# Attention scores of a fused graph network: from two float32r parts to three bf16 parts of q and k

**Profile.** One profiled execution on the slowest core, in us unless ns is written; L12 is line 12 of the kernel. 1 busy time (PEld: TensorE's weight loads), 2 busy tenths in 40 slices (PEclk: granted clock), 3 DMA queues, 4 the chain that ended last, 5 costly groups with the idle time before them and its releaser, 6 DMA issues. The chain is left out here.

```text
span 1198.3 us, 20375 instructions
## 1 busy us (share of the span) xinstructions
PE 1156.8 (97%) x6771; PEld 721.2 (60%) x6771; DVE 1037.4 (87%) x2919; ACT 788.6 (66%) x1653; POOL 288.0 (24%) x346
## 2 busy tenths in 40 slices
PE   8989999999999999999999999999999999999785
PEld 3546665766566565765666575666656566566453
DVE  5777899898999989899999989899998999997534
ACT  1536578595858759585867859585775958486522
POOL 3021231403132140313223140413214031412210
PEclk9989999999999999999999999999999999999999
DMA  7541514324151523324161432415152332200000
GB/s 180 158 103 27 141 36 103 75 62 91 56 111 36 124 54 88 89 58 84 37 141 37 100 78 63 90 53 114 37 124 54 83 86 58 59 1 10 1 9 9
DMA packets 30824, 87.57 MB, mean 73 GB/s; under 512 B 5120, under 2 KB 5632, under 8 KB 26624
## 3 DMA queue, kind: packets, MB, share of 16 engines
q1 hardware_dynamic: 25920, 68.97, 21.0%
q0 software_dynamic: 4608, 16.78, 8.5%
q10 hardware_dynamic: 192, 0.52, 0.2%
HBM read 77.60 MB, written 25.17 MB: 86 GB/s over the span
## 5 line engine op out<-in xcount | busy, mean ns | idle before, releaser
L1186 DVE CUSTOM_DVE_ANT_0 ring<-ring,barred 128x512 f32<-128x512 f32 x512 | 345.0, 707 | 31.0 <-PE ring L757 22.8
L1008 ACT ACTIVATE probs<-ring 128x512 f32<-128x512 f32 x512 | 275.8, 599 | 73.1 <-PE ring L781 59.1
L757 PE MATMUL ring<-k_pack,q_pack 65*128 65x512 f32 x512 | 222.7, 489 | 6.2 <-DMA k_pack<-bounce_k 3.6
L1193 DVE SCALAR_TENSOR_TENSOR probs<-barred,probs 128x2048 f32<-128x2048 bf16 x80 | 181.9, 2288 | 12.0 <-ACT probs L1008 11.6
L1413 POOL TENSOR_TENSOR spread_mid<-moments_mid,eps_tile 128x4 f32<-128x4 f32 x64 | 13.7, 214 | 573.8 <-DVE moments_mid L1208 573.8
L776 PE MATMUL ring<-q_pack,k_pack 66*128 66x512 f32 x320 | 135.0, 466 | 3.8 <-ACT probs L1008 3.1
L799 PE MATMUL C_bank<-probs,values 128*32 128x512 f32 x1024 | 127.3, 603 | 0.7 <-DVE probs L1193 0.7
L757 PEld LDWEIGHTS ring<-k_pack,q_pack 65*128 65x128 f32 x512 | 92.5, 192 | 54.4 <-issue 18.2
L1088 ACT ACTIVATE agg_T<-B_bank 128x512 f32<-128x512 f32 x64 | 38.1, 595 | 119.2 <-PE B_bank L894 119.2
L894 PE MATMUL B_bank<-is_rel,part_hi 128*128 128x512 f16 x256 | 97.8, 382 | 3.4 <-ACT agg_T L1088 3.2
L894 PE MATMUL B_bank<-is_rel,part_lo 128*128 128x512 f16 x256 | 97.8, 382 | 0.0
(11 more groups left out here) (164 smaller groups left out, 2237.6 us busy)
## 6 DMA issues: line engine op xcount, KB each, us to landing
q_pack<-bounce_q SPq DMA_DIRECT2D x62, 256.0 KB, 4.1
k_pack<-bounce_k SPq DMA_DIRECT2D x62, 256.0 KB, 5.7
codes<-adj POOLq DMA_DIRECT2D x16, 512.0 KB, 5.5
codesT<-adjT POOLq DMA_DIRECT2D x16, 512.0 KB, 5.3
bounce_k<-k_hi SPq DMA_DIRECT2D x16, 512.0 KB, 3.0
x_turned<-xT SPq DMA_DIRECT2D x16, 256.0 KB, 3.3
bounce_q<-q_hi SPq DMA_DIRECT2D x16, 256.0 KB, 3.5
bounce_q<-q_lo SPq DMA_DIRECT2D x16, 256.0 KB, 3.7
```

Source lines behind the costliest of these rows:

```text
L757: nc.tensor.matmul(bank_of(g, "S", n)[:, :], q_pack[0:ONE_ROW + 1, h, t * P:(t + 1) * P], k_pack[0:ONE_ROW + 1, h, :], start=True, stop=Tr ...
L1008: nc.scalar.activation(probs[slot % 4][:, j, :], bank_of(g, "T", n)[:, :], ACT.Exp, scale=SCALE).then_inc(exped, 1)
L1186: nc.vector.tensor_tensor_reduce(out=bank, in0=bank, in1=barred[p][:, n % TILES, :], scale=1.0, scalar=-3e38, op0=ALU.add, op1=ALU.max, ac ...
L1193: nc.vector.scalar_tensor_tensor(probs[n % 4][:, :, :], barred[p][:, kt:kt + 1, :].broadcast_to((P, GROUP, NODES)), -NEVER, probs[n % 4][: ...
```

**Timings so far.**

| quantity | value |
|---|---|
| median of 3 runs | 1199.85 us (1199.38 to 1200.26) |
| the profiled execution's own time | 1200.55 us |
| its span in the profile | 1198.3 us |
| granted TensorE clock, mean | 0.992 of full speed |
| TensorE busy | 1156.8 us (97%) |
| weight loads busy (overlap TensorE) | 721.2 us (60%) |
| VectorE busy | 1037.4 us (87%) |
| ScalarE busy | 788.6 us (66%) |
| GpSimd busy | 288.0 us (24%) |

**Computes.**

```python
qkv = x @ Wqkv.T + bqkv
q, k, v = (heads(t) for t in jnp.split(qkv, 3, axis=-1))     # (B, 8, 512, 16)
scores = jnp.einsum('bhqd,bhkd->bhqk', q * scale, k)
scores = jnp.where(allowed[:, None], scores, -jnp.inf)
attn = jax.nn.softmax(scores, axis=-1)
ctx = jnp.einsum('bhqk,bhkd->bhqd', attn, v)
```

**Modification.**

- q and k are each split into three bf16 parts instead of two float32r ones. ScalarE writes the first part from PSUM (as before), VectorE the float32 rest (as before), ScalarE then copies the rest to bf16 (new, `second`), GpSimd subtracts that copy (new, `third`).
- Six products in 96 rows: the q parts go to places (3,4,5), (0,1), (2) and the k parts to (0,2,4), (1,3), (5), each written by one transfer that repeats its source.
- The shift takes two bf16 rows. VectorE splits the negated maxima in two (new, `split`, two operations on 16 columns, twice a graph); TensorE turns both in one bf16 product.
- S multiplies 96 rows of bf16 (before 65 of float32r), T 98 (before 66). Transfers wait for 96 rather than 64 counts of `bounced`.
- The lists of all engines, the idle products and their places are new.

```diff
-PACK = 64
-ONE_ROW, SHIFT_ROW = PACK, PACK + 1
+PACK = 96
+SHIFT_ROWS = 2
+Q_PLACES = (slice(3, 6), slice(0, 2), slice(2, 3))
+K_PLACES = (slice(0, 5, 2), slice(1, 4, 2), slice(5, 6))
...
-        q_pack = sb("q_pack", [SHIFT_ROW + 1, HEADS, NODES], F32R)
-        k_pack = sb("k_pack", [SHIFT_ROW + 1, HEADS, NODES], F32R)
+        q_parts = [sb(f"q_part{i}", [P, NODES], BF16) for i in range(3)]
+        k_parts = [sb(f"k_part{i}", [P, NODES], BF16) for i in range(3)]
+        qk_rest = [sb(f"qk_rest{i}", [P, NODES]) for i in range(2)]
+        q_pack = sb("q_pack", [PACK + SHIFT_ROWS, HEADS, NODES], BF16)
+        k_pack = sb("k_pack", [PACK + SHIFT_ROWS, HEADS, NODES], BF16)
...
-        shift = sb("shift", [GROUP * TILES, P], F32R)
+        max_parts = sb("max_parts", [P, GROUPS, SHIFT_ROWS, GROUP * TILES], BF16)
+        shift = sb("shift", [SHIFT_ROWS * GROUP * TILES, P], BF16)
...
+            def bounce_part(i, g, p, n):
+                src = (q_parts, k_parts)[n][i]
+                places = (Q_PLACES, K_PLACES)[n][i]
+                count = 3 - i
+                sp.dma_start((bounce_q, bounce_k)[n][p][places].rearrange("b p n -> p b n"),
+                             src[:, :].rearrange("p (o n) -> p o n", o=1)
+                             .broadcast_to((P, count, NODES))).then_inc(bounced, 16)
...
-                    nc.tensor.matmul(bank_of(g, "S", n)[:, :], q_pack[0:ONE_ROW + 1, h, t * P:(t + 1) * P],
-                                     k_pack[0:ONE_ROW + 1, h, :], start=True, stop=True).then_inc(scored, 1)
+                    nc.tensor.matmul(bank_of(g, "S", n)[:, :], q_pack[0:PACK, h, t * P:(t + 1) * P],
+                                     k_pack[0:PACK, h, :], start=True, stop=True).then_inc(scored, 1)
                 if what == "M":
-                    pe.wait_ge(maxed, g * 32 + 16 * (n + 1))
+                    pe.wait_ge(max_split, g * 2 + (n + 1))
                     wait_bank(pe, g, "M", n)
-                    nc.tensor.transpose(bank_of(g, "M", n)[0:GROUP * TILES, 0:P], maxima[:, n * 16:(n + 1) * 16],
-                                        ident).then_inc(max_turned, 1)
+                    nc.tensor.matmul(bank_of(g, "M", n)[0:SHIFT_ROWS * GROUP * TILES, 0:P],
+                                     max_parts[:, n, :, :].rearrange("p o x -> p (o x)"), ident16[:, :], start=True,
+                                     stop=True).then_inc(max_turned, 1)
...
+                if what == "second":
+                    act.wait_ge(qk_left, g * 2 + (n + 1))
+                    nc.scalar.activation((q_parts, k_parts)[n][1][:, :], qk_rest[n][:, :],
+                                         ACT.Copy).then_inc(qk_second, 1)
...
+                if what == "split":
+                    dve.wait_ge(maxed, g * 32 + 16 * (n + 1))
+                    if not first(g):
+                        dve.wait_ge(max_turned, g * 2 + (n - 1))
+                    own = maxima[:, n * 16:(n + 1) * 16]
+                    nc.vector.tensor_scalar(max_parts[:, n, 0, :], own, -1.0, None, ALU.mult).then_inc(max_first, 1)
+                    dve.wait_ge(max_first, g * 2 + (n + 1))
+                    nc.vector.scalar_tensor_tensor(max_parts[:, n, 1, :], own, -1.0, max_parts[:, n, 0, :], ALU.mult,
+                                                   ALU.subtract).then_inc(max_split, 1)
...
+                if what == "third":
+                    pool.wait_ge(qk_second, g * 2 + (n + 1))
+                    nc.gpsimd.tensor_tensor((q_parts, k_parts)[n][2][:, :], qk_rest[n][:, :],
+                                            (q_parts, k_parts)[n][1][:, :], ALU.subtract).then_inc(qk_third, 1)
```

More of the change, by code:

```diff
@@ L130 @@
[L130 to L134, removed]
@@ L138 @@
+    attn.T.12 mid.gat_h.1 late.near2.1 late.near2.2 attn.S.29 late.root.1 attn.S.30 attn.S.31 attn.T.13 late.near_w.1
+    attn.T.14 attn.T.15 attn.M.1 attn.V.1 attn.V.2 mid.gat_turn.0 mid.gat_turn.1 attn.T.16 attn.T.17 attn.T.18
+    mid.gat_turn.2 mid.gat_turn.3 attn.T.19 attn.V.3 attn.T.20 mid.gat_sum.0 attn.T.21 attn.T.22 attn.T.23
+    mid.gat_sum.1 mid.gat_sum.2 attn.T.24 mid.gat_sum.3 attn.T.25 attn.T.26 attn.T.27 attn.T.28 attn.T.29 attn.T.30
+    attn.T.31 attn.V.4
 """)
@@ L151 @@
[L151 to L155, removed]
@@ new lines @@
+    attn.S.10@1 attn.S.11@1 attn.S.12@1 mid.turn_z.0@0 attn.S.13@1 attn.S.14@1 mid.ff1.0@0 mid.ff1.1@0 attn.S.15@1
+    mid.ff1.2@0 mid.ff1.3@0 attn.M.0@1 attn.S.16@1 attn.S.17@1 mid.ff2.0@0 mid.ff2.1@0 mid.ff2.2@0 mid.ff2.3@0
+    attn.T.0@1 attn.T.1@1 attn.S.18@1 attn.S.19@1 attn.T.2@1 attn.T.3@1 attn.S.20@1 attn.S.21@1 attn.T.4@1 attn.V.0@1
+    attn.S.22@1 attn.S.23@1 attn.T.5@1 attn.T.6@1 attn.T.7@1 attn.S.24@1 attn.S.25@1 attn.T.8@1 attn.S.26@1
+    attn.S.27@1 attn.T.9@1 attn.T.10@1 mid.turn_y1.0@0 attn.T.11@1 mid.gat_right.0@0 mid.gat_h.0@0 attn.S.28@1
@@ new lines @@
+    late.rel.0@13 attn.S.8@15 mid.wo.0@14 attn.S.9@15 attn.S.10@15 late.agg.4@13 late.agg.5@13 late.rel.1@13
+    late.rel.2@13 late.agg.6@13 late.agg.7@13 attn.S.11@15 attn.S.12@15 attn.S.13@15 mid.turn_z.0@14 late.rel.3@13
+    attn.S.14@15 mid.ff1.0@14 mid.ff1.1@14 attn.S.15@15 mid.ff1.2@14 mid.ff1.3@14 attn.S.16@15 attn.S.17@15
+    attn.M.0@15 mid.ff2.0@14 mid.ff2.1@14 mid.ff2.2@14 mid.ff2.3@14 attn.T.0@15 attn.T.1@15 late.turn_y3.0@13
+    attn.S.18@15 late.near1.0@13 attn.S.19@15 late.near1.1@13 attn.T.2@15 attn.S.20@15 attn.S.21@15 late.root.0@13
@@ L210 @@
-    late.elu.1@3 mid.gat_turn.2@2 mid.gat_turn.3@2 attn.T.18@1 attn.T.19@1 attn.T.20@1 attn.T.21@1 attn.T.22@1
-    attn.T.23@1 attn.T.24@1 attn.C.0@1 attn.T.25@1 attn.T.26@1 attn.T.27@1 attn.T.28@1 attn.T.29@1 attn.T.30@1
-    attn.T.31@1 mid.apply.3@2 mid.high.0@2 mid.C.1 late.agg.0 late.apply.1@3 next.proj.0 mid.back.0 late.agg.1
-    late.agg.2 late.agg.3 next.proj.1 mid.z.0 mid.ff1.0 mid.ff1.1 mid.ff1.2 attn.M.0 mid.ff1.3 late.apply.0
-    late.high.0
+    next.proj.2@0 attn.T.0@1 attn.T.1@1 late.y3.0@3 late.near.0@3 attn.T.2@1 attn.T.3@1 attn.T.4@1 attn.T.5@1
@@ new lines @@
+    late.elu.0@3 attn.T.6@1 attn.T.7@1 late.part.0@3 late.h1.0@3 mid.apply.2@2 attn.T.8@1 attn.T.9@1 mid.y1.0@2
+    attn.T.10@1 attn.T.11@1 late.part.1@3 mid.h.0@2 attn.T.12@1 mid.leaky.0@2 mid.h.1@2 mid.leaky.1@2 mid.leaky.2@2
+    mid.leaky.3@2 mid.gat_top.0@2 late.near.1@3 mid.gat_exp.0@2 attn.T.13@1 mid.gat_exp.1@2 mid.gat_exp.2@2 attn.M.1@1
+    mid.gat_exp.3@2 attn.T.14@1 attn.T.15@1 late.elu.1@3 mid.gat_turn.0@2 mid.gat_turn.1@2 attn.T.16@1 attn.T.17@1
+    mid.gat_turn.2@2 mid.gat_turn.3@2 attn.T.18@1 attn.T.19@1 attn.T.20@1 attn.T.21@1 attn.T.22@1 attn.T.23@1
@@ L215 @@
+    attn.C.0@1 attn.T.24@1 attn.T.25@1 attn.T.26@1 attn.T.27@1 attn.T.28@1 attn.T.29@1 attn.T.30@1 attn.T.31@1
+    mid.apply.3@2 mid.high.0@2 mid.C.1 late.agg.0 next.proj.0 late.apply.1@3 mid.back.0 next.second.0 late.agg.1
+    late.agg.2 next.proj.1 late.agg.3 mid.z.0 next.second.1 mid.ff1.0 mid.ff1.1 mid.ff1.2 mid.ff1.3 late.apply.0
+    attn.M.0 late.high.0 late.degree.0
 """)
 ACT_RAMP = order("""
-    next.proj.0@1 next.proj.1@1 attn.M.0@0 next.proj.2@1 attn.T.0@0 attn.T.1@0 attn.T.2@0 attn.T.3@0 attn.T.4@0
@@ L228 @@
-    attn.T.29@1 attn.T.30@1 attn.T.31@1 mid.apply.3@0 mid.high.0@0 mid.C.1@1 next.proj.0@3 late.agg.0@0 mid.back.0@1
-    next.proj.1@3 late.agg.1@0 late.agg.2@0 late.agg.3@0 mid.z.0@1 mid.ff1.0@1 mid.ff1.1@1 mid.ff1.2@1 mid.ff1.3@1
-    attn.M.0@2 late.apply.0@0 late.high.0@0
+    next.proj.0@1 next.proj.1@1 next.second.0@1 next.second.1@1 next.proj.2@1 attn.M.0@0 attn.T.0@0 attn.T.1@0
+    attn.T.2@0 attn.T.3@0 attn.T.4@0 attn.T.5@0 attn.T.6@0 attn.T.7@0 attn.T.8@0 attn.T.9@0 attn.T.10@0 attn.T.11@0
@@ new lines @@
+    attn.T.12@0 attn.T.13@0 attn.T.14@0 attn.M.1@0 attn.T.15@0 attn.T.16@0 attn.T.17@0 attn.T.18@0 attn.T.19@0
+    attn.T.20@0 attn.T.21@0 attn.T.22@0 attn.C.0@0 attn.T.23@0 attn.T.24@0 attn.T.25@0 attn.T.26@0 attn.T.27@0
+    attn.T.28@0 attn.T.29@0 attn.T.30@0 attn.T.31@0 mid.C.1@0 next.proj.0@2 mid.back.0@0 next.proj.1@2 next.second.0@2
+    next.second.1@2 next.proj.2@2 mid.z.0@0 mid.ff1.0@0 mid.ff1.1@0 mid.ff1.2@0 mid.ff1.3@0 attn.M.0@1 attn.T.0@1
+    attn.T.1@1 attn.T.2@1 attn.T.3@1 attn.T.4@1 attn.T.5@1 attn.T.6@1 attn.T.7@1 attn.T.8@1 mid.apply.2@0 mid.y1.0@0
@@ new lines @@
+    attn.T.9@1 attn.T.10@1 attn.T.11@1 mid.h.0@0 mid.leaky.0@0 mid.leaky.1@0 mid.h.1@0 attn.T.12@1 mid.leaky.2@0
+    mid.leaky.3@0 mid.gat_top.0@0 attn.T.13@1 mid.gat_exp.0@0 mid.gat_exp.1@0 mid.gat_exp.2@0 attn.M.1@1
+    mid.gat_exp.3@0 attn.T.14@1 attn.T.15@1 mid.gat_turn.0@0 mid.gat_turn.1@0 attn.T.16@1 attn.T.17@1 attn.T.18@1
+    mid.gat_turn.2@0 mid.gat_turn.3@0 attn.T.19@1 attn.T.20@1 attn.T.21@1 attn.T.22@1 attn.T.23@1 attn.C.0@1
+    attn.T.24@1 attn.T.25@1 attn.T.26@1 attn.T.27@1 attn.T.28@1 attn.T.29@1 attn.T.30@1 attn.T.31@1 mid.apply.3@0
@@ L231 @@
+    mid.high.0@0 mid.C.1@1 late.agg.0@0 next.proj.0@3 next.proj.1@3 mid.back.0@1 late.agg.1@0 late.agg.2@0
```

(126 more changed lines are left out.)

282 lines of the change are left out of this document (103 added, 179 removed), and 23 rows, old and new, of the table FILL.

**Forecast.** The prediction took TensorE to bound the kernel, VectorE a close second. Of 56 us gross gain it let 30 us pass and took off 3 for the longer first chain: 1,173 us, range 1,150 to 1,200.

**Effect.** New time over old: 1.0024, so close to no change.

The changed kernel takes 1202.78 us (median of 18 runs, 1200.96 to 1205.32), the kernel before 1200.03 us in the same runs: a ratio of 1.0024 with a 95% interval of 1.0015 to 1.0033. It is slower by a quarter of a per cent; the forecast was 1,173 us.

What follows compares the result with a forecast made beforehand.

Steps and rivals of the forecast that it cites:

- The saving per product: Score products on TensorE: float32r at 0.275 us each falls to 0.22 in bf16, 56 us gross over 1,024 products.
- a long load that is poorly hidden: Score products on TensorE: float32r weight load takes 192 ns against 98 for 16-bit, and mostly stands alone between other work.
- TensorE bounds the kernel where the change acts: Steady part: TensorE is busy for 71.49 of 72.00 us, with VectorE a close second at 67.11.
- A little over half of the gross gain passes: Whole kernel: VectorE lets only 30 us of TensorE's 56 us saving through to the time.
- VectorE's slack of 4.9 us in 72: Steady part: VectorE's idle time, put at some 75 us over the span, part of it waiting which stays.
- The splits: VectorE: 64 small added operations that split the maxima, at 164 ns each, cost 10 us.
- A longer first chain: First graph: added ScalarE copies and GpSimd subtractions lie in series ahead of the scores, costing 3 us.
- The rival: Whole kernel: float32r products already hidden, TensorE gains nothing, splits and longer first chain remain; about 1,210 us; slower given 0.16.

**Why the prediction was wrong.**

**The main cause.** The change had next to nothing to give where TensorE sets the pace, and its new order cost 0.65 us in most rounds. A steady round, one graph's worth of work, takes 68.5 us. In its first stretch of 27.5 us TensorE is busy without a gap. There a float32r score product took hardly longer than a bf16 one: with the bf16 parts put into the old order of all engines (1210.3 us in all), that stretch, with 15 score products in it, went from 27.51 to 27.44 us. The other 41.0 us are set by other engines, VectorE above all: four more products there cost 0.07 us, a mask of 0.69 us moved into it cost 0.59. With the bf16 parts in the old order the round was 68.66 us, against 68.53 before.

The new order then made the kernel slower than before: VectorE's mask of one relation (2048 columns) met a GpSimd sum and lasted 1.35 us instead of 0.69; in the two rounds where it ran free the first stretch was 27.69 and 27.70 us instead of 28.34. Nine rounds at 0.65 us are 5.9 of the 9.2 us that the steady rounds lost. An end that is 6.3 us shorter hides most of that loss.

**The saving per product (0.055 us x 1,024 = 56 us): wrong by size, and the step that failed first.** The forecast put a float32r product at 0.275 us and a bf16 one at 0.22. The 0.275 was read off two float32r products that started at 623.42 and a next group that started at 623.97. But the start shown for the first lies before the end of the transposes ahead of them. Over the whole stretch (kernel before, TensorE, start us and length):

```profile
623.07 0.60 PE L707 MATMUL A_pair<-wts,z_mid 128*128 128x128 f32 x4
```

From 623.07 to 623.97 are 0.90 us for four transposes and two products. The transposes alone take 0.44 us in the changed kernel, 497.46 to 497.90:

```profile
497.46 0.60 PE L716 MATMUL A_pair<-wts,z_mid 128*128 128x128 f32 x4
497.90 1.06 PE L913 MATMUL B_bank<-wts,agg_T 128*128 128x128 f32 x8
```

which leaves 0.23 us for each float32r product. A bf16 one takes (482.96 - 482.31) / 3 = 0.217 us:

```profile
482.31 0.81 PE L766 MATMUL ring<-k_pack,q_pack 96*128 96x512 bf16 x3
482.96 1.04 PE L823 MATMUL A_pair<-wts,ctx_T 128*128 128x128 f32 x8
```

So the saving is about 0.013 us apiece where the products follow other work closely, 0.2 us in the 15 of a first stretch. The weight load fell from 192 to 97 ns, and there it was hidden in either type. The forecast's other ground, a long load that is poorly hidden, did hold in places: where TensorE had been waiting and the load could start only with its product, a float32r product kept the engine 0.34 us (447.76 to 448.10), a bf16 one 0.23 (732.10 to 732.33, bf16 in the old order):

```profile
447.76 0.50 PE L757 MATMUL ring<-k_pack,q_pack 65*128 65x512 f32 x1 [0.21 <-ACT probs L1008]
448.10 0.38 PE L707 MATMUL B_bank<-wts,act_out 128*128 128x128 f32 x2
```

```profile
732.10 0.39 PE L763 MATMUL ring<-k_pack,q_pack 96*128 96x512 bf16 x1 [0.25 <-ACT probs L1019]
732.33 0.60 PE L713 MATMUL B_bank<-wts,act_out 128*128 128x128 f32 x4
```

About 14 of a round's 64 products were such, and all lay in the second stretch. There TensorE's busy time fell from 40.51 to 39.83 us with the bf16 parts in the old order, while the stretch went from 41.02 to 41.22.

**"TensorE bounds the kernel where the change acts": true for 27.5 of 68.5 us.** Its busy time, 71.49 of 72 us, could not show that, for it counts each product's way through the array (0.38 us at starts 0.217 us apart). With four score products of each stretch of the changed kernel issued twice, 0.86 us of work more in each, the first grew by 0.65 us and the second by 0.07.

**"A little over half of the gross gain passes" (30 us): wrong.** In a usual round before, VectorE waited 2.2 us for TensorE, 35 us over sixteen graphs. So 30 us would have taken nearly all of these waits away, and with the old order kept the round got no shorter. (VectorE's slack of 4.9 us in 72 makes 81 us over the span, not some 75; the forecast's sum does not use it.)

**The splits (10 us): the size held, 11.7 us of VectorE's time.** With them left out the time fell by 4.7 us only, and in the traces 2.3 us of the difference lie in the eleven steady rounds; the one of a graph's two that lies in the first stretch cost it nothing.

**A longer first chain (3 us): its size fits one pair of traces, its effect on the time is not shown.** The first score product started at 23.64 us instead of 20.58 (in the traces of the other runs with bf16 parts at 21.34 to 23.93). The first graph's `ctx` still came earlier, at 75.14 us instead of 77.44, but the two are not alike: in the kernel before the granted clock was 0.50 from 70.2 to 77.0 us, after TensorE had been busy for 2.45 of 5.20 us, and in the changed kernel, busy for 4.90 of these, it stayed at 1.00.

**The rival** (products already hidden, splits and chain remain, 1,210 us) had the mechanism. That the bf16 parts in the old order came out at 1210.3 us is luck, though: in the traces 8.8 us of the loss lie ahead of the third graph and 2.1 in the eleven rounds, where most of the rival's 10 us for the splits would have been. The new lists won back all but 2.8 us.

What stays open: which change in the lists or the idle products made the end 6.3 us shorter, the clock's 1.7 us at most aside; what the 0.18 us are that the first stretch keeps without the stall; and whether an order exists in which both the mask and the offset are free without loading VectorE's own stretch. Taking the stall away by moving the mask, and a small VectorE operation on four columns that GpSimd held up as well, brought 1203.86 us, no gain: 0.59 us left the one stretch and entered the other.
